# Four graph layers in one kernel: roots by Ln and Exp, norms on two engines, the third layer reassociated, a bias added at eviction, and a new merge

### Which function is being tuned?

```python
def _layernorm(x, axis=-1, eps=1e-05):
    m = jnp.mean(x, axis=axis, keepdims=True)
    v = jnp.var(x, axis=axis, keepdims=True)
    return (x - m) / jnp.sqrt(v + eps)
...
    # L1: attention by sigmoids
    h = jnp.einsum('bni,di->bnd', x, W) + b
    s1 = h @ a1
    s2 = h @ a2
    logits = s1[:, :, None] + s2[:, None, :] + att_b
    att = jax.nn.sigmoid(logits) * adj
    ...
    # L2: five graph convolutions, two deep, on the first 25 nodes only
    dinv = jnp.where(deg == 0, 0.0, deg_safe ** (-0.5))
    norm_adj = dinv[:, :, None] * A * dinv[:, None, :]
    support = jnp.einsum('bnd,de->bne', x, W)
    out = jnp.einsum('bnm,bme->bne', norm_adj, support) + b
    return jax.nn.relu(out)
...
    x = _layernorm(x + _L0_gnn_ref(x, adj, L0_gnn_W, L0_gnn_a), axis=-1)
    x = _layernorm(x + _L1_gnn_ref(x, adj, nodemask, L1_gnn_W, L1_gnn_b, L1_gnn_a1, L1_gnn_a2, L1_gnn_att_b), axis=-1)
    x = _layernorm(x + _L2_gnn_ref(x, adj, L2_gnn_W1, L2_gnn_b1, L2_gnn_W2, L2_gnn_b2, L2_gnn_fusion_w), axis=-1)
    x = _layernorm(x + _L3_gnn_ref(x, adj, adj, L3_gnn_W_q, L3_gnn_W_k, L3_gnn_W_v, L3_gnn_W_e, L3_gnn_W_o), axis=-1)
```

### What was edited?

Roots: every square root with a reciprocal behind it becomes an Ln and an Exp with scale -0.5 on ScalarE, and the tables are loaded by explicit instructions, one set for Ln and Exp and one for the sigmoid. Norms: of each of the first three, VectorE does tiles 0 to 3 and GpSimd tiles 4 to 7. The third layer (L2): its first product is reassociated, (x^T n) first and then the weights, and it touches only tile 0; the norm of tiles 1 to 7, their transposes and the upper half of the queries, keys and values stand beside it. L1's bias is added by VectorE as it reads PSUM, in place of a product with a row of ones. Some copies on GpSimd are gone, and `ORDER` is new for all engines (not shown).

```diff
@@ scalar: roots
+            def tables(name="natural_log_exp_and_others"):
+                if loaded[0] != name:
+                    nc.scalar.preload_act_table_set(name)
+                loaded[0] = name
...
-                def root(layer):
-                    act.wait_ge(ln_aggr, at(ln_aggr, b, NT * (layer + 1)))
-                    nc.scalar.activation(sd[:], mv[:, :, 1], ACT.Sqrt, bias=epst[:, 0:1]).then_inc(ln_root, 1)
+                def root(n, tiles, upto):
+                    act.wait_ge(ln_aggr, at(ln_aggr, b, upto))
+                    tables()
+                    nc.scalar.activation(sd[:, tiles], mv[:, tiles, 1], ACT.Ln, bias=epst[:, 0:1]).then_inc(ln_log, 1)
+                    act.wait_ge(ln_log, at(ln_log, b, n))
+                    nc.scalar.activation(sd[:, tiles], sd[:, tiles], ACT.Exp, scale=-0.5).then_inc(ln_root, 1)
...
+                    tables("sigmoid_and_others")
                     nc.scalar.activation(oT[:, t % 2], cs[:, 0], ACT.Sigmoid, bias=s2[:, t:t + 1]).then_inc(sig_ok, 1)
@@ gpsimd: half of the norms
+                for layer in range(2):
+                    yield "norm", layer
+                    pool.wait_ge(ln_root, at(ln_root, b, layer + 1))
+                    for t in range(QT, NT):
+                        pool.tensor_scalar(X[:, b % 2, t], yr[:, t], mv[:, t, 0:1], sd[:, t:t + 1],
+                                           ALU.subtract, ALU.mult).then_inc(lnp_ok, 1)
+                yield "norm rest"
+                pool.wait_ge(ln_root, at(ln_root, b, 3))
+                for t in range(QT, NT):
+                    pool.tensor_scalar(X[:, b % 2, t], X[:, b % 2, t], mv[:, t, 0:1], sd[:, t:t + 1],
+                                       ALU.subtract, ALU.mult).then_inc(lnp_ok, 1)
@@ scalar: evictions of the third layer
-                copy(x25T[:], banks(0, 1)[:, 0:GN], x25_ok)
-                yield "sup1"
-                act.wait_ge(sup1_ps, at(sup1_ps, b, 1))
-                copy(sup1, banks(0, 3)[0:GN, 0:G * DH], sup1_ok)
+                copy(y25[:], banks(2, 1)[:, 0:G * GN], x25_ok)
+                yield "mean2 rest"
+                root(3, slice(1, NT), 3 * NT - 1)
+                yield "x3T", 1
+                act.wait_ge(x3T_ps, at(x3T_ps, b, 1))
+                copy(xT[:, HALF:N], banks(1, 1), x3T_ok)
@@ vector: norms, bias at eviction
-                norm(0, yr, xr)
+                dve.wait_ge(ln_root, at(ln_root, b, 1))
+                norm(0, yr, xr, range(QT))
                 yield "h1x"
-                dve.wait_ge(h1_ps, at(h1_ps, b, 1))
-                for _, bank, t, k in threes():
-                    nc.vector.tensor_copy(s2[:, t:t + k], bank[:, 0:k * (D + 1)].rearrange(
-                        "p (t n) -> p t n", t=k)[:, :, D]).then_inc(s2_ok, 1)
+                for n, bank, t, k in threes():
+                    both = bank[:, 0:k * (D + 1)].rearrange("p (t n) -> p t n", t=k)
+                    dve.wait_ge(h1_ps, at(h1_ps, b, n + 1))
+                    nc.vector.tensor_tensor(hx[:, t:t + k, 0:D], both[:, :, 0:D],
+                                            b1c[:, 0:D].unsqueeze(1).broadcast_to([P, k, D]), ALU.add).then_inc(h1_ok, 1)
+                    nc.vector.tensor_scalar(s2[:, t:t + k], both[:, :, D], b1c[:, D:D + 1], None, ALU.add)\
+                        .then_inc(s2_ok, 1)
...
+                means(2, xr, range(1, QT), 2 * NT + QT - 1)
+                dve.wait_ge(lnp_ok, at(lnp_ok, b, 2 * QT))
+                means(2, xr, range(QT, NT), 3 * NT - 1)
+                yield "ln2 rest"
+                dve.wait_ge(ln_root, at(ln_root, b, 3))
+                norm(2, xr, xr, range(1, QT))
...
+                yield from split(1)
                 yield "o25"
...
-                means(2, xr)
+                means(2, xr, range(1), 3 * NT)
...
+                norm(2, xr, xr, range(1))
+                yield from split(0)
@@ tensor: bias product gone, third layer
                     for i in range(k):
-                        out = bank[:, i * (D + 1):(i + 1) * (D + 1)]
-                        mm(out, ones[0:1, :], b1x[:], start=True, stop=False)
-                        last = mm(out, xT[:, (t + i) * P:(t + i + 1) * P], w1x[:], start=False, stop=True)
-                last.then_inc(h1_ps, 1)
+                        last = mm(bank[:, i * (D + 1):(i + 1) * (D + 1)], xT[:, (t + i) * P:(t + i + 1) * P], w1x[:],
+                                  start=True, stop=True)
+                    last.then_inc(h1_ps, 1)
...
-                tr(banks(0, 1)[:, 0:GN], xr[0:GN, 0], ident[0:GN, 0:GN]).then_inc(x25_ps, 1)
-                yield "sup1"
+                mm(banks(2, 1)[:, 0:G * GN], xr[0:GN, 0], nT[:].rearrange("p g n -> p (g n)"), start=True, stop=True)\
+                    .then_inc(x25_ps, 1)
+                yield "h25"
...
-                for c in range(0, G * DH, HALF):
-                    w = min(HALF, G * DH - c)
-                    last = mm(banks(0, 3)[0:GN, c:c + w], x25T[:], w2a[:, c:c + w], start=True, stop=True)
-                last.then_inc(sup1_ps, 1)
-                yield "h25"
-                pe.wait_ge(sup1_ok, at(sup1_ok, b, 1)).then_inc(waits_alone, 1)
                 for n in range(2 * G):
-                    last = mm(banks(0, 1)[:, n * GN:(n + 1) * GN], sup1[:, n * P:(n + 1) * P], nT[:, n // 2],
-                              start=True, stop=True)
+                    g = n // 2
+                    last = mm(banks(2, 1)[:, P + n * GN:P + (n + 1) * GN], w2a[:, n * P:(n + 1) * P],
+                              y25[:, g * GN:(g + 1) * GN], start=True, stop=True)
                 last.then_inc(h25_ps, 1)
+                yield "x3T", 1
+                turn_normed(b, 2, 1, 1, x3T_ps)
...
+                yield "qk", 0, 1
+                qk_half(b, 0, 1)
                 yield "o25"
...
+                yield "qk", 1, 1
+                qk_half(b, 1, 1)
+                yield "v", 1
+                v_half(b, 1)
+                yield "x3T", 0
```

More of the change, by code:

```diff
@@ L45 @@
 SLOTS = 8
+QK_BANK = {(0, 1): 1, (1, 1): 1, (0, 0): 2, (1, 0): 0}
 QUARTERS = 4
@@ L179, in build @@
         w1s = sb("w1s", [P, P])
-        b1x = sb("b1x", [1, D + 1])
+        b1c = sb("b1c", [P, D + 1])
         w2a = sb("w2a", [P, G * DH])
@@ L268, in build @@
         fus = spare[0:GN, 5, 0:G]
+        b1x = onT[0:1, 6 * P:7 * P + 1]
         PER = {}
@@ L294, in build @@
         agr_ok = signal("agr_ok", 2)
-        mask_ok = signal("mask_ok")
         deg_ok = signal("deg_ok", 3)
-        degroot_ok = signal("degroot_ok")
-        dinv_ok = signal("dinv_ok", 3)
+        degroot_ok = signal("degroot_ok", 2)
+        dinv_ok = signal("dinv_ok", 2)
         nadj_ok = signal("nadj_ok")
@@ L301, in build @@
         nadjT_ok = signal("nadjT_ok")
-        xT_ps = signal("xT_ps", 2)
-        xT_ok = signal("xT_ok", 2)
+        xT_ps = signal("xT_ps", 4)
+        xT_ok = signal("xT_ok", 4)
         h0_ps = signal("h0_ps")
@@ L310, in build @@
         tBE_ok = signal("tBE_ok", 2)
-        v0_ok = signal("v0_ok", 2)
+        v0_ok = signal("v0_ok")
         hsum_ps = signal("hsum_ps")
@@ L327, in build @@
         ln_aggr = signal("ln_aggr", 3 * NT)
[L328 to L331, removed]
+        ln_root = signal("ln_root", 4)
+        ln_log = signal("ln_log", 4)
+        ln_ok = signal("ln_ok", 3 * QT)
+        lnp_ok = signal("lnp_ok", 3 * QT)
+        h1_ps = signal("h1_ps", 3)
         h1_ok = signal("h1_ok", 3)
@@ L353, in build @@
         neg_ok = signal("neg_ok", 4 * NT)
-        x3T_ps = signal("x3T_ps")
-        x3T_ok = signal("x3T_ok")
+        x3T_ps = signal("x3T_ps", 2)
+        x3T_ok = signal("x3T_ok", 2)
         qk_ps = signal("qk_ps", 4)
@@ L360, in build @@
         rest_ok = signal("rest_ok", 4)
-        part2_ok = signal("part2_ok", 2)
-        part3_ok = signal("part3_ok", 2)
+        part2_ok = signal("part2_ok", 4)
+        part3_ok = signal("part3_ok", 4)
         parts_out = signal("parts_out", 48)
@@ L472, in early @@
                 if b > 0:
-                    sp.wait_ge(ln_ok, at(ln_ok, b - 1, 2 * NT))
+                    sp.wait_ge(ln_ok, at(ln_ok, b - 1, 2 * QT))
+                    sp.wait_ge(lnp_ok, at(lnp_ok, b - 1, 2 * QT))
                 sp.dma_start(yr[:], x_d[b]).then_inc(x_in, 16)
@@ L604, in early @@
                 pool.tensor_tensor(v0[:, :, :, 0:D0], hx[:, :, 0:D].rearrange("p t (h d) -> p t h d", h=H0),
[L605 to L608, removed]
+                                   v0[:, :, :, D0:D0 + 1].broadcast_to([P, NT, H0, D0]), ALU.mult).then_inc(v0_ok, 1)
                 for g in range(2):
@@ L657, in _ @@
         def _(act):
+            loaded = [None]
+            def tables(name="natural_log_exp_and_others"):
+                if loaded[0] != name:
+                    nc.scalar.preload_act_table_set(name)
+                loaded[0] = name
             def copy(out, in_, s, scale=1.0):
@@ L668, in early @@
                     act.wait_ge(v_ps, at(v_ps, b - 1, 2))
```

(226 more changed lines are left out.)

62 lines of the change are left out of this document (26 added, 36 removed), and 79 rows, old and new, of the table ORDER.

### What does the profiler show before the change?

The page is one execution under the profiler, slowest core; times in us unless marked ns, Lnnn a source line. Parts: engine busy times, 40 slices in busy tenths (PEclk is TensorE's granted clock), DMA queues, the critical chain, the costliest instruction groups (busy, mean ns, idle before and its releaser), DMA issues. The chain is left out here.

```text
span 2296.1 us, 27886 instructions
## 1 busy us (share of the span) xinstructions
PE 1904.3 (83%) x9293; PEld 791.9 (34%) x9293; DVE 1488.5 (65%) x3832; ACT 983.6 (43%) x1539; POOL 246.5 (11%) x364
## 2 busy tenths in 40 slices
PE   2654679798987999799888989888997998889897
PEld 2242223532253323533234323533235332343222
DVE  2642676567866688567865679566775678656663
ACT  1021124463454535454453634554344543536555
POOL 3000111011101101001110111011010011101110
PEclk9966779799988999789987999889997899879999
DMA  5013220250202421132212511033211322103200
GB/s 123 1 37 74 46 51 28 42 124 21 59 14 74 101 42 41 42 81 55 46 38 46 120 35 48 10 87 88 42 42 42 83 51 46 37 10 79 65 28 10
DMA packets 152207, 121.23 MB, mean 53 GB/s; under 512 B 77502, under 2 KB 143871, under 8 KB 150016
## 3 DMA queue, kind: packets, MB, share of 16 engines
q1 hardware_dynamic: 151040, 102.68, 18.9%
q0 software_dynamic: 1024, 16.78, 3.6%
HBM read 102.51 MB, written 33.55 MB: 59 GB/s over the span
## 5 line engine op out<-in xcount | busy, mean ns | idle before, releaser
L782 ACT ACTIVATE ring<-ps 128x512 f32<-128x512 f32 x1024 | 600.2, 597 | 691.9 <-PE ps L1320 671.7
L1039 DVE CUSTOM_DVE_ANT_0 junk<-ps,neg 128x512 bf16<-128x512 f32 x1024 | 676.0, 688 | 325.3 <-PE ps L1307 277.8
L1307 PE MATMUL ps<-qk 96*128 96x512 bf16 x1024 | 395.0, 407 | 81.5 <-DVE mx L1039 79.6
L1319 PE MATMUL ps<-negT,identb 128*128 128x512 bf16 x1024 | 413.8, 404 | 39.9 <-ACT ring L782 16.0
L1320 PE MATMUL ps<-qk 97*128 97x512 bf16 x1024 | 411.2, 402 | 0.0
L583 POOL TENSOR_SCALAR neg<-adjb 128x512 bf16<-128x512 bf16 x256 | 170.7, 667 | 1425.4 <-DVE mx L1039 1263.3
L900 DVE SCALAR_TENSOR_TENSOR ringa<-cs,tE,adjT 128x1024 f32<-128x1024 f32 x256 | 319.3, 1302 | 5.3 <-PE ps L1189 5.3
L1330 PE MATMUL ps<-ring,v 128*32 128x512 f32 x2048 | 282.4, 624 | 17.8 <-ACT ring L782 17.8
L1189 PE MATMUL ps<-ringa,v 128*64 128x512 f32 x1024 | 258.6, 629 | 44.6 <-DVE ringa L900 31.0
L1319 PEld LDWEIGHTS ps<-negT,identb 128*128 128x128 bf16 x1024 | 102.1, 100 | 427.7 <-issue 157.2
L1307 PEld LDWEIGHTS ps<-qk 96*128 96x128 bf16 x1024 | 103.5, 102 | 315.6 <-DVE mx L1039 183.6
(11 more groups left out here) (168 smaller groups left out, 1486.3 us busy)
## 6 DMA issues: line engine op xcount, KB each, us to landing
adjb<-adj SPq DMA_DIRECT2D x256, 128.0 KB, 2.2
adj<-in_adj POOLq DMA_DIRECT2D x32, 512.0 KB, 8.6
qk<-k_parts SPq DMA_DIRECT2D x32, 256.0 KB, 8.1
q_parts<-ringa SPq DMA_DIRECT2D x16, 384.0 KB, 3.3
k_parts<-ringa SPq DMA_DIRECT2D x8, 768.0 KB, 4.7
qk<-q_parts SPq DMA_DIRECT2D x16, 384.0 KB, 4.6
yr<-in_x SPq DMA_DIRECT2D x8, 512.0 KB, 9.1
xr<-in_x SPq DMA_DIRECT2D x8, 512.0 KB, 5.2
```

What stands on the lines that cost most here:

```text
L782: nc.scalar.activation(ring[:, n % SLOTS], banks(BANK["score", b, k], 1), ACT.Exp)\
L1039: nc.vector.tensor_tensor_reduce(out=junk[:, k % 2], in0=banks(BANK["max", b, k], 1), in1=neg[:, t % 2, half * HALF:(half + 1) * HALF], sc ...
L1307: mm(free(("max", b, k)), qs[0:KQ, u, q, t * P:(t + 1) * P], ks[0:KQ, 4 * (u // 2) + q, half * HALF:(half + 1) * HALF], start=True, stop=T ...
L1319: mm(out, identb[:], negT[:, b % 2, t, half * HALF:(half + 1) * HALF], start=True, stop=False)
```

### How fast was the old version?

| what | value |
|---|---|
| time, median of 3 (lowest, highest) | 2295.74 us (2291.58, 2301.47) |
| profiled execution: its own time, span | 2298.02 us, 2296.1 us |
| TensorE busy | 1904.3 us (83%) |
| VectorE busy | 1488.5 us (65%) |
| ScalarE busy | 983.6 us (43%) |
| GpSimd busy | 246.5 us (11%) |
| 910 to 1180 us: TensorE, VectorE, ScalarE, GpSimd busy | 237.04, 190.00, 127.64, 29.08 us |
| 100 to 370 us: the same | 174.61, 150.44, 59.12, 24.70 us |
| granted TensorE clock, 910 to 1180 us | 0.92 |

### What happened to the run time?

Faster: a run takes 9.0% less time than it did.

The kernel after takes 2091.97 us (median of 4; 2081.93 to 2103.70), beside 2298.60 us before: a ratio of 0.910 with a 95% interval of 0.905 to 0.916, so 207 us less. The forecast was 2216 us with a range of 2155 to 2290.

What follows compares the result with a forecast made beforehand. The prediction took TensorE to bound the steady part. It summed 77 us over 7 overlapped graphs and 16 us in the first graph's early chain to 93 us, discounted 13 us, and forecast 2296 - 80 = 2216 us, range 2155 to 2290.

Steps and rivals of the forecast that it cites:

- 8 us a graph: TensorE work expected to go in each graph: 4.2 us of second-layer bias product plus 3.8 us in the third layer.
- its 4.2 us: Second layer: the bias product's TensorE time for a graph, expected to go as the bias moves to VectorE's eviction.
- the 3.8 us forecast: Third layer: a first product of 4.5 us gives way to one with 125 columns, estimated at 0.7 us.
- together 11 us over 7 overlapped graphs: Steady part: 8 us of TensorE work and 3 us of waits saved in each graph, 77 us in all.
- 3 us of waits for table loads: ScalarE: about 8 of 12 table loads go, 10 us a graph, counted as 3 us for scores waiting behind a load.
- The discount of 13 us: Whole kernel: 13 us taken off the summed saving of 93 us for waits that the new order brings.
- The way to a slower time: TensorE waits on GpSimd's late norm or VectorE's larger eviction, some 16 us a graph: about 2315 us; chance of slower 0.10.
- The first graph's early chain: Runs alone; third layer's input to root should save about 10 us, bias and shared norms 6 us: 16 us.

### Why was the prediction wrong?

The forecast was 2216 us, the kernel took 2092. The main cause of the gain that was not forecast is TensorE's clock. A steady graph before had about 43 of 267.0 us at 1.2 GHz, after 14 of 238.3 us; as the same products start 0.43 us apart there and 0.22 us apart at 2.4 GHz, that alone is 12 to 14 of the 28.7 us that a graph lost, some 85 to 100 of 207 us over seven overlapped graphs. The Trainium skill ("TensorE: Matmul & The Clock Gate", section "Terms") puts the penalty of throttled time at that time times one minus the ratio of the clock, here a half; the trace agrees as far as TensorE is busy (0.22 for 0.43 us). That it is a cause by itself is shown by the roots: with them alone in the kernel before, TensorE's products unchanged, the kernel took 2259.5 for 2299.6 us, its 1024 score products fell from 402 to 395 ns, and a steady graph lost 6.4 us, of which 6.2 are half of the time that TensorE was no longer busy at the lower level.

Which parts of the change take time at the lower level away was tested one by one. The bias taken out of TensorE, the bias product widened to 128 rows and the roots, each alone in the kernel before, brought the 43.7 us a graph at the lower level to 25.9, 32.1 and 32.8 us; the norms put back on VectorE and the third layer put back in a row, each in the kernel after, brought 15.0 us to 24.6 and 36.2. Why each of them does so was not taken apart further.

That TensorE bounds the steady part was right, and so was about the size of its work: 8 us a graph were forecast to go, and 8 to 9 us are found, with up to 4 us of doubt from unrecorded products. The sizes inside were off. The bias product cost more than its 4.2 us, because its alternation with 128-row products slowed those too (they fell from 4.5 to 1.9 us with it gone and the clock higher). The reassociated layer gave less than the 3.8 us forecast: its new product took 0.5 us, but the sum left out the products behind it, which went from 2.4 to 3.6 us.

The step that failed is "together 11 us over 7 overlapped graphs". It held 8 us of work and 3 us of waits for table loads, and no clock; a graph lost 28.7 us, 7 of them by fewer waits and 12 to 14 by the clock. The granted clock stood in the table of the profile before, 0.92 in the steady part, but no term of the sum uses it. Cut by stage it is 0.80 over the 101 us from the first norm to the values and 1.00 over the rest of the same graph, and this stretch is what the change rebuilds.

The discount of 13 us for waits that a new order brings had the wrong sign. Bias, roots and the reassociated layer in the old order gave 105 us (2194.1 us); the order, the work beside the third layer, the norms shared with GpSimd and the smaller edits gave 102 us more. Putting the norms back on VectorE alone costs 42 us (2134.1 us); putting the work of tiles 1 to 7 behind the third layer in place of beside it costs 90 us (2182.5 us), by a wait for GpSimd and a clock of 0.55 behind it. How these 102 us are shared between the run lengths and the overlap stays open.

The way to a slower time, TensorE waiting for a norm that GpSimd does late, was a real one: with the work of tiles 1 to 7 behind the third layer TensorE waited 8 us a graph for it. In the kernel after, the waits for GpSimd are 0.2 us in a graph.

The first graph's early chain, forecast 16 us shorter, is 17.5 us shorter (199.3 to 181.8 us between the first two evictions of `hsum`), but two errors cancel in it, and that the total came out is luck: 6 us were put down to the stages ahead of the third layer and 10 us to that layer and the work done beside it, and measured were 11.5 us ahead of the layer's input (131.4 to 119.9 us from the first eviction) and 6.0 us from there on.

### What carries over to other kernels?

Cut the granted clock by stage before a sum is made. Where a stretch that TensorE bounds runs at the lower level, shortening the waits or the thin products ahead of it pays twice: for itself, and for half of the time at 1.2 GHz that it ends. Parts of such a change are not additive: here 80 and 40 us alone, but 105 us with a third part beside them. That each takes away the same low stretch would explain it and fits the clock (25.9 us a graph at the lower level with the bias alone, 32.8 with the roots alone, 29.4 with the three together), but was not shown.

### What was not expected of the hardware?

Products whose stationary tile has one row, alternated with products of 128 rows, came every 0.42 us; with 128 rows in both, as many columns, every 0.22 us. The Trainium skill ("TensorEngine Tiling (Array Packing)", section "Key Properties") says that a change of the tiling mode drains TensorE; the trace fits it, if one row is such a mode, which no run here shows. It is not the single row as such: in the kernel after, the third layer's products with a row of ones alternate with products of 25 rows, and they come every 0.22 us (start, duration):

```profile
869.99 0.38 PE L1337 MATMUL ps<-ringa,nT 25*25 25x128 f32 x2
870.21 0.38 PE L1336 MATMUL ps<-b2b,ones 1*25 1x128 f32 x2
870.43 0.38 PE L1337 MATMUL ps<-ringa,nT 25*25 25x128 f32 x2
```

And a norm of one 128x128 tile took GpSimd 0.81 us and VectorE 0.36 us in the kernel after:

```profile
L622 POOL TENSOR_SCALAR xr<-yr,mv,sd 128x128 f32<-128x128 f32 x8 | 6.4, 812 | 10.7 <-ACT sd L683 10.7
L894 DVE TENSOR_SCALAR xr<-yr,mv,sd 128x128 f32<-128x128 f32 x8 | 2.3, 356 | 0.0
```

Sharing it still paid 42 us: with VectorE alone TensorE's other time was 3.7 us a graph longer, and 25 us of a graph lay at the lower level in place of 14.
